# Graph attention layer: the output bias moves from TensorE into the table that the scatters add to

### Which function is being tuned?

```python
h = relu(layernorm(x))
Q, K, V = h @ Wq, h @ Wk, h @ Wv                      # per head
scores = (Q[dst] * K[src]).sum(-1) * SCALE
attn_max = zeros.at[dst].max(scores)
w = exp(scores - attn_max[dst])
w = w / (zeros.at[dst].add(w)[dst] + 1e-08)
agg = zeros.at[dst].add(V[src] * w)                   # one row for each node
out = agg @ Wo_w + Wo_b
out = layernorm(h + out) * g1 + b1
ffn = gelu(out @ W1 + fb1) @ W2 + fb2
result = x + layernorm(out + ffn) * g2 + b2
```

### What does the change do?

- The table's fills read a tile of four bias rows for each partition (`wide_bias`, `FW = 4`) that lies in a part of `vt` not yet written, in two transfers for each of its 50 pieces, and are spread over the steps 0 to 19 of the score stage instead of 0 to 24. ScalarE waits for the fills in step 21, before it writes that part of `vt`.
- The scatters add their rows to the table (`compute_op=ALU.add`). The bias products of TensorE, and what prepared them, are left out.
- The pieces of the second softmax part move from behind groups 1 to 9 to behind groups 2 to 9.
- TensorE runs ten products whose result nobody reads (`fillers`) around the first two groups' products of the message stage.

```diff
+FW = 4
+FILLED_BY = 20
...
-            sp.dma_start(bias_row[:], wo_b.broadcast_to([P, D])).then_inc(bias_in, 16)
+            sp.dma_start(wide_bias, wo_b.rearrange("o (r d) -> o r d", r=1).broadcast_to([P, FW, D])).then_inc(bias_in, 16)
...
-                for n in range(2 * s, 2 * s + 2):
-                    sp.dma_start(table[n], bias_row[:].rearrange("p (r d) -> p r d", r=1)
-                                 .broadcast_to([P, FR, D])).then_inc(filled, 16)
+                if s < FILLED_BY:
+                    for n in range(NFILL * s // FILLED_BY, NFILL * (s + 1) // FILLED_BY):
+                        for half in range(FR // FW):
+                            sp.dma_start(table[n][:, half * FW:(half + 1) * FW, :], wide_bias).then_inc(filled, 16)
...
+                if s == FILLED_BY + 1:
+                    act.wait_ge(filled, 16 * NFILL * (FR // FW))
...
-    DURING_MESSAGES = {1: (0,), 2: (1,), 3: (2,), 4: (3,), 5: (4,), 6: (5,), 7: (6, 7), 8: (8,), 9: (9,)}
-    EXP_DURING_MESSAGES = 3
+    DURING_MESSAGES = {2: (0,), 3: (1,), 4: (2,), 5: (3,), 6: (4,), 7: (5, 6), 8: (7, 8), 9: (9,)}
+    EXP_DURING_MESSAGES = 4
...
+    def fillers(pe, times):
+
+        for n in range(times):
+            nc.tensor.matmul(Y[1][:, 0:2, :], spread[0][:, 0, :], ab[0][:], start=True, stop=True, skip_group_check=True)
...
+                if s == 0:
+                    pe.wait_ge(shared.v_out, KD * EG)
+                    fillers(pe, 4)
                 pe.wait_ge(cast_done, g + 1)
                 pe.wait_ge(msg_done, KD * g)
                 for c in range(KD):
                     nc.tensor.matmul(Bs[:, c, 0:w], spread[0][:, c, :], ab[g % 4][:, 0:w], start=True, stop=True).then_inc(b_done, 1)
+                if s == 0:
+                    fillers(pe, 6)
                 pe.wait_ge(total_done, KD * g)
...
-            for j in range(edge_blocks(s)):
-                nc.tensor.matmul(Y[r][:, j, :], ones[:], bias[:], start=(j % 2 == 0), stop=False, skip_group_check=True)
             for j in range(edge_blocks(s)):
                 for k in range(KD):
                     ins = nc.tensor.matmul(Y[r][:, j, :], total[r][:, k, j * P:(j + 1) * P], wo_rows[:, k, :],
-                                           start=False, stop=(k == KD - 1), skip_group_check=True)
+                                           start=(j % 2 == 0 and k == 0), stop=(k == KD - 1), skip_group_check=True)
             ins.then_inc(y_done, 1)
...
-        pool.wait_ge(shared.filled, 16 * NFILL)
+        pool.wait_ge(shared.filled, 16 * NFILL * (FR // FW))
...
                     agg_dram, bass.IndirectOffsetOnAxis(row_of[:, g * GT + j:g * GT + j + 1], 0),
-                    rows[g % 4][:, j, :], None, bounds_check=N - 1, oob_is_err=False,
+                    rows[g % 4][:, j, :], None, bounds_check=N - 1, oob_is_err=False, compute_op=ALU.add,
                 ).then_inc(scattered[g % 4], 16)
```

More of the change, by code:

```diff
@@ L54 @@
 Programs = namedtuple("Programs", "sync gpsimd vector scalar tensor")
-Joints = namedtuple("Joints", "load first_loads constants weights casts first_products")
-Kept = namedtuple("Kept", "bias_row cols score spread row_of wo_rows bias_hi bias ones")
+Joints = namedtuple("Joints", "load first_loads weights casts first_products")
+Kept = namedtuple("Kept", "cols score spread row_of wo_rows")
 Shared = namedtuple("Shared", "ident_done places_free h_done lo_done v_out prod_done s_out filled stored ab_out")
@@ L75, in score_stage @@
     w_lo = [sb(f"a_w{n}_lo", [P, KD, D], f32r) for n in "qkv"]
-    bias_row, cols, score = kept.bias_row, kept.cols, kept.score
+    cols, score = kept.cols, kept.score
+    wide_bias = vt[:].rearrange("p k e -> p (k e)")[:, 23 * GT * D:24 * GT * D].rearrange("p (r d) -> p r d", d=D)
     stats = sb("a_stats", [P, 4, 2, GT, 6])
@@ L149, in gpsimd @@
         def gpsimd(pool):
-            messages.constants(pool)
             pool.wait_ge(idx_in, 16)
@@ L589, in message_node_stage @@
     spread, row_of, wo_rows = kept.spread, kept.row_of, kept.wo_rows
-    bias_hi, bias, ones = kept.bias_hi, kept.bias, kept.ones
     flat = vt[:].rearrange("p k e -> p (k e)")
@@ L602, in spot @@
         return flat[0:rows, at:at + n]
-    first = 10 * GT * D
-    bias_raw, bias_part, ones_raw = spot(first, 2, D), spot(first + D, 2, D), spot(first + 2 * D, 2, P)
     first = 12 * GT * D
@@ L613, in message_node_stage @@
     T, FF = banks[:, 0, :], banks[:, 1:4, :]
-    loaded, consts, same_done = sem("c_loaded"), sem("c_consts"), sem("c_same_done")
+    loaded, same_done = sem("c_loaded"), sem("c_same_done")
     index_done, prep, cast_done = sem("c_index_done"), sem("c_prep"), sem("c_cast_done")
@@ L701, in load @@
         sp.dma_start(wo_rows[:], wo.rearrange("(k p) n -> p k n", p=P)).then_inc(loaded, 16)
-        sp.dma_start(bias_raw, wo_b.broadcast_to([2, D])).then_inc(loaded, 16)
     def load_ab(sp, g):
@@ L716, in first_loads @@
             load_ab(sp, g)
-    def constants(pool):
-        nc.gpsimd.memset(ones_raw, 1.0).then_inc(consts, 1)
     def heads_of(ident, first):
@@ L725, in weights @@
     def weights(dve):
-        dve.wait_ge(loaded, 64)
+        dve.wait_ge(loaded, 48)
         nc.vector.tensor_tensor(same, dst, nxt, ALU.is_equal).then_inc(same_done, 1)
@@ L730, in weights @@
         dve.wait_ge(index_done, 1)
-        dve.wait_ge(consts, 1)
         dve.wait_ge(shared.ident_done, 2)
@@ L735, in weights @@
             nc.vector.tensor_tensor(spread[n][:].rearrange("p k (h e) -> p (k h) e", e=HD), hi, lo, ALU.add).then_inc(prep, 1)
[L736 to L744, removed]
+        dve.wait_ge(prep, 2)
+        nc.vector.tensor_copy(same[:, 0:1], ident[:, 0:1]).then_inc(shared.places_free, 2)
+    def fillers(pe, times):
+        for n in range(times):
+            nc.tensor.matmul(Y[1][:, 0:2, :], spread[0][:, 0, :], ab[0][:], start=True, stop=True, skip_group_check=True)
     def first_products(pe):
-        pe.wait_ge(prep, 7)
+        pe.wait_ge(prep, 2)
         pe.wait_ge(cast_done, 1)
@@ L824, in tensor @@
             pe.wait_ge(total_done, KD * s + KD)
-            if s == 0:
-                pe.wait_ge(shared.v_out, KD * EG)
-            elif s == 1:
+            if s == 1:
                 pe.wait_ge(shared.s_out, EG)
-            else:
+            elif s >= 2:
                 pe.wait_ge(rows_done, s - 1)
-            for j in range(edge_blocks(s)):
-                nc.tensor.matmul(Y[r][:, j, :], ones[:], bias[:], start=(j % 2 == 0), stop=False, skip_group_check=True)
             for j in range(edge_blocks(s)):
@@ L1204, in message_node_stage @@
     return (Programs(sync, gpsimd, vector, scalar, tensor),
-            Joints(load, first_loads, constants, weights, casts, first_products))
+            Joints(load, first_loads, weights, casts, first_products))
 def program(nc, x, ends_cols, dst_row_cols, next_cols, dst_windows, wq, wk, wv, wo, wo_b, g1, b1, fb2, g2, b2,
@@ L1228, in program @@
         softmax = Softmax(nc, kept, sem, shared, dst_windows, score_dram, ab_dram, windows)
-        small = Kept(kept("a_bias_row", [P, D]), [kept(f"a_cols{r}", [P, GT * H]) for r in range(2)],
+        small = Kept([kept(f"a_cols{r}", [P, GT * H]) for r in range(2)],
                      [kept(f"a_score{r}", [GT * H, P]) for r in range(2)],
                      [kept(f"c_spread_{n}", [4 * H, KD, P], f32r) for n in "ba"], kept("c_row_of", [P, EG * GT], i32),
-                     kept("c_wo", [P, KD, D]), kept("c_bias_hi", [2, D], f32r), kept("c_bias", [2, D], f32r),
-                     kept("c_ones", [2, P], f32r))
+                     kept("c_wo", [P, KD, D]))
         with ExitStack() as early:
```

### What does the profiler show before the change?

How to read it: one execution, slowest core, us unless ns; L and a number is a source line. 1 busy time by engine, 2 the same in 40 slices (tenths; PEclk the granted TensorE clock), 3 DMA queues, 4 the chain that set the end, 5 groups by cost and what they waited for, 6 DMA issues and landing times.

```text
span 1770.6 us, 31203 instructions
## 1 busy us (share of the span) xinstructions
PE 1649.6 (93%) x10497; PEld 1473.7 (83%) x10497; DVE 1514.1 (86%) x4621; ACT 1289.9 (73%) x2370; POOL 1267.0 (72%) x1282
## 2 busy tenths in 40 slices
PE   3888878798997999999999999999999999999997
PEld 3777767786766898998998998998998998998997
DVE  2476766686773899999999999999999999999997
ACT  1465656562223788888888888888888888888884
POOL 7355654404666888888888888888888888888883
PEclk7898999998998999999999999999999999999999
DMA  5376876664434677777777777777777777777761
GB/s 163 104 253 211 256 225 194 216 203 141 140 94 125 129 174 175 174 175 175 174 176 174 174 177 174 173 177 171 176 179 172 174 178 171 174 179 172 173 139 66
DMA packets 132355, 303.39 MB, mean 171 GB/s; under 512 B 15422, under 2 KB 71710, under 8 KB 132196
## 3 DMA queue, kind: packets, MB, share of 16 engines
q0 software_dynamic: 42336, 138.54, 38.2%
q1 hardware_dynamic: 89860, 162.86, 28.1%
HBM read 134.09 MB, written 118.53 MB: 143 GB/s over the span
## 4 chain that ended last, share of the span: by engine, by line
PE 76%; DVE 8%; issue 5%; ACT 4%; another core or an unknown queue 4%; DMA 2%; SPq 1%; POOL 0%; DVEq 0%; POOLq 0%; ACTq 0%
PE banks L882 31%; PE banks L871 31%; PE banks L857 5%; PE banks L358 3%; PE banks L835 2%; PE banks L366 2%; DVE c_total L905 1%; DVE a_hts_lo L234 1%; ACT a_hs L316 1%; PE banks L350 1%; ACT a_hd L316 1%; PE banks L380 1%; DVE c_msg L896 1%; DVE a_stats L180 1%
## 5 line engine op out<-in xcount | busy, mean ns | idle before, releaser
L882 PE MATMUL banks<-d_w_hi,d_act_hi 128*128 128x256 f32 x1564 | 454.1, 290 | 0.0
L882 PE MATMUL banks<-d_w_hi,d_act_lo 128*128 128x256 f32 x1564 | 436.7, 279 | 0.0
L882 PE MATMUL banks<-d_w_lo,d_act_hi 128*128 128x256 f32 x1564 | 436.0, 279 | 0.0
L1086 ACT ACTIVATE vt<-vt,d_zx_nmr,d_zx_rstd 128x256 f32<-128x256 f32 x391 | 223.1, 595 | 141.6 <-POOL d_zx_nmr L1201 141.6
L871 PE MATMUL banks<-d_zt_hi,d_w_hi 128*128 128x512 f32 (+1 forms) x784 | 310.3, 396 | 1.5 <-DVE d_zt_lo L979 1.4
L871 PE MATMUL banks<-d_zt_lo,d_w_hi 128*128 128x512 f32 (+1 forms) x784 | 310.4, 396 | 0.0
L871 PE MATMUL banks<-d_zt_hi,d_w_lo 128*128 128x512 f32 (+1 forms) x784 | 310.2, 396 | 0.0
L882 PEld LDWEIGHTS banks<-d_w_hi,d_act_lo 128*128 128x128 f32 x1564 | 294.6, 188 | 0.0
L882 PEld LDWEIGHTS banks<-d_w_hi,d_act_hi 128*128 128x128 f32 x1564 | 294.4, 188 | 0.1
L882 PEld LDWEIGHTS banks<-d_w_lo,d_act_hi 128*128 128x128 f32 x1564 | 294.0, 188 | 0.0
L1183 POOL TENSOR_TENSOR vt<-vt,d_g_row 128x1024 f32<-128x1024 f32 x98 | 287.2, 2930 | 2.9 <-ACT vt L1086 2.9
(11 more groups left out here) (173 smaller groups left out, 3772.8 us busy)
## 6 DMA issues: line engine op xcount, KB each, us to landing
agg_scratch<-a_bias_row SPq DMA_DIRECT2D x50, 1024.0 KB
vt<-in_x SPq DMA_DIRECT2D x97, 512.0 KB
vt<-agg_scratch POOLq DMA_DIRECT2D x97, 512.0 KB, 5.5
vt<-vt POOLq DMA_DIRECT2D x97, 512.0 KB, 7.4
out<-vt SPq DMA_DIRECT2D x97, 512.0 KB, 2.9
a_xd<-in_x,a_idx POOLq DMA_INDIRECT x98
a_xs<-in_x,a_idx POOLq DMA_INDIRECT x98
score_scratch<-a_score SPq DMA_DIRECT2D x98, 4.0 KB
```

The source lines that it names most:

```text
L882: ins = nc.tensor.matmul(Y[s % 2][:, j, :], a[:, c, j * P:(j + 1) * P], w[:, c, :], start=False, stop=(c == KF - 1 and w is w2_lo), skip_g ...
L1086: ins = nc.scalar.activation(zn[gz % 2][:, j, :], z[gz % ZR][:, j, :], ACT.Identity, bias=zx_nmr[:, at % NR, 0, j:j + 1], scale=zx_rstd[:, ...
```

### How long did it take before?

| what | value |
|---|---|
| median of 3 runs | 1762.97 us (1756.87 to 1764.55) |
| the profiled execution: its time | 1772.51 us |
| the profiled execution: its span | 1770.6 us |
| TensorE busy, share of the span | 1649.6 us (93%) |
| VectorE busy | 1514.1 us (86%) |
| ScalarE busy | 1289.9 us (73%) |
| GpSimd busy | 1267.0 us (72%) |
| granted TensorE clock, mean (of 1) | 0.969 |

### Faster or slower?

Slower: a run takes 2.3% more time than it did.

The change makes the kernel slower: 1806.93 us as the median of 10 runs, beside 1764.13 us for 10 runs of the kernel before on the same chip. The ratio, which is estimated from all the runs and so is not exactly that of the two medians, is 1.0226, with a 95% interval of 1.0197 to 1.0255. The prediction was 1745 us.

A forecast was written before the change was run, and what follows sets the result against it. The prediction took GpSimd's 98 scatters, which must land before the node blocks, as the bound; gains of 3, 5, 8 and 2 us, 18 us together, led to 1745 us, with a range of 1730 to 1766 us.

The forecast's parts named there:

- the scatters on GpSimd set when the node stage starts: Between score products and node blocks, about 155 us: node blocks begin only after the last of 98 scatters has landed.
- issuing an accumulating transfer costs GpSimd no more than a plain one: Scatters on GpSimd: adding was to cost no more issue time than writing, so no extra time was counted.
- a transfer of 512 KB that adds and lands in 5.5 us: Profile row cited for the scatters: taken as enough bandwidth for 128 KB each 1.3 us.
- the 1.3 us for which there was room: Scatter stretch: the interval in which each 128 KB adding scatter had to be carried.
- strongest way to the other side: Scatters: reading the table first holds each to 1.6 us, not 1.28; costs 31 us, gives 1776 us; slower by over 0.5%: 0.13.
- the 18 us of gains: Whole change: 3 us earlier first scatter, 5 us gap, 8 us bias products, 2 us lighter queue.
- the score stage would be unchanged: Score stage, ahead of the scatters: expected to stay as it was, like the node blocks.
- a small gain of 2 us: Table fills: ending earlier, in 4 KB pieces instead of 1 KB, they lighten the queue; last scores land sooner, 2 us.
- earlier first scatter: Start of the scatter stretch, 404.24 us before the change: the first scatter was to start earlier, gaining 3 us.
- gap: GpSimd's 6.29 us pause among the scatters: moving the second softmax part one group back nearly closes it, gaining 5 us.
- bias products: TensorE, four per group of edges, 15.8 us in all: removing them gains half, 8 us.
- keep the clock up: Fillers on TensorE: they keep its clock up before the first Wo products, which took 5.80 us.

### Why was the prediction wrong?

The main cause of the slowdown is that a scatter which adds holds GpSimd for 1.56 us where one that writes holds it for 0.98 us, for the same 128 rows. With the issue of 0.30 us the 98 scatters need 182 us instead of 126 us, and the node stage starts when the last has landed. The pauses in the old stretch of 155 us, some 29 us, absorbed a part of these 57 us; the kernel lost 33 us: with the add taken out of the new kernel alone the time fell from 1806.9 to 1773.8 us, and with the add put into the old kernel alone it rose from 1766.0 to 1799.1 us. Why the instruction is longer when it adds stays open.

Point by point:

- That the scatters on GpSimd set when the node stage starts was right; the end of the last scatter and the start of the node stage both moved by 37 us, nearly the whole difference of the two spans.
- That issuing an accumulating transfer costs GpSimd no more than a plain one was the step that failed: it put at nothing a term of 0.58 us for each of the 98 scatters. It was argued from a transfer of 512 KB that adds and lands in 5.5 us, which is a statement about the bandwidth of the DMA engines and not about the engine that issues; and by that figure 128 KB take 1.38 us, not the 1.3 us for which there was room. That transfer's own time on GpSimd, 0.92 us in the trace before, would have misled too: it is no longer than that of a writing scatter. The adding scatter was 0.6 us longer from the first one on, and its median stayed at 1.562 us when each row was cut to half its bytes. So the cost goes with the number of rows, or with the scatter, and not with the bytes.
- The Trainium skill, "Perfetto Trace Analysis", section "DMA Instruction — SWDGE (GPSIMD)", says that for a transfer issued by GpSimd the profile reports the time until the last descriptor is written and not until the data has moved. The trace agrees as far as it goes: half the bytes left the instruction at 1562 ns, and after the last one the data still took 2.08 us to land. That an adding scatter needs more descriptors fits the packets, three times as many for the same 10.3 MB, but no run here counted descriptors.
- The prediction's strongest way to the other side was that an adding scatter takes 1.6 us instead of 1.28 us with its issue, because the table must be read first; this was to cost 31 us and give a kernel of 1776 us. The size of the loss was near (29.5 us in the traces, 33 us in the two runs), but by luck: a scatter with its issue took 1.86 us, which is 57 us for all, and the pauses, which that sum left out, took up about half. Its reason is not borne out: with half the bytes to read the instruction was as long. The kernel came out 31 us above its 1776 us, because in place of the 18 us of gains that it started from the rest of the change lost 8 us (1773.8 us with writing scatters, 1766.0 us before).
- That the score stage would be unchanged, and the larger pieces of the fills a small gain of 2 us, was the second miss, and it had the sign wrong. With writing scatters the new fills cost 15.5 us (1773.8 against 1758.4 us). A run with 4 KB pieces at the old rate took 1775.4 us, one with 1 KB pieces at the new rate 1762.6 us: this points to the pieces, though the ten times of either run spread over both long and short ones. What shows is that ScalarE's copy of the transposed rows starts up to 5 us late in the first steps, that TensorE idles behind it, and that its mean granted clock falls from 0.97 to 0.83 in that stretch. What holds ScalarE stays open.
- The gains of 3, 5 and 8 us (earlier first scatter, gap, bias products) were too large: with writing scatters and the old fills, what remains of the change saved 7.6 us and not 16, about 4 us of it between the first scatter and the node stage (153 us instead of 158 us). The wait of VectorE for the last scores did close (8.21 us before, 0.86 us in that run), but GpSimd's longest pause only went from 6.29 to 3.98 us. The fillers did not keep the clock up: the first group's products with Wo took 6.5 us at a mean granted clock of 0.56 (mostly its lower level, 1.2 of 2.4 GHz) after the change, and 5.8 us at 0.63 before it. And GpSimd still waited 21 us for rows after its first scatter in the run with writing scatters and the old fills, in a stretch of 151 us, where it had waited 22 us before the change; so the products that were taken from TensorE were for the most part not what it waited for.

Together: 7.6 us saved, 15.5 us lost to the fills and 33.1 us to the add make the 41 us between the kernel after and the kernel before as it ran beside these experiments (1765.96 us). The three are the steps of one chain of kernels, so they must add up; what bears the largest one out is the add put into the old kernel alone, with 33.2 us.

### What carries over to other kernels?

When a transfer changes its kind (write to add), price it on the engine that issues it, from a row of that very kind or from a run of one such transfer, before counting on what the other engines are spared; here 0.16 us of TensorE for each block of rows was traded for 0.58 us on the engine whose queue set the end. Larger pieces in a background transfer need not be a gain either: here the kernels with them were slower, so measure the steps of the stage that runs beside the transfer, and measure often enough to see whether the times fall into two groups. And where one engine paces the stretch, work taken from another does not shorten it: here ScalarE's waits for row buffers came to 64.8 us in its place.

### What was not expected of the hardware?

- An indirect scatter of 128 rows of 1 KB from SBUF to HBM that adds takes GpSimd 1.56 us instead of 0.98 us (medians of 98; the shortest are 1.550 and 0.982 us), and the same for rows of 512 bytes.
- Such scatters make three times the packets (13968 for 4656) and take 3.3 times the DMA engines' time for the same 10.3 MB.
- With fills of HBM in 4 KB pieces the median was 17 us above that with 1 KB pieces at 2 MB a step (1775.4 and 1758.4 us), and 11 us at 2.5 MB a step (1773.8 and 1762.6 us, with overlapping intervals); the loss shows in steps of 16.5 us where 12.3 us were possible.
- Ten products that nobody reads, in the 8 us ahead of the first products with Wo, left TensorE at a mean granted clock of 0.94 in those 8 us and at 0.56 in the 6.5 us behind them, though it had been busy without a break, at 1.00, in the 20 us before those 8.
